# Attention to second expert layer: routing and scatters one batch sooner, last output projection moved into the first expert blocks

**Profiler page.** The page is one execution under the profiler, slowest core; times in us unless marked ns, Lnnn a source line. Parts: engine busy times, 40 slices in busy tenths (PEclk is TensorE's granted clock), DMA queues, the critical chain, the costliest instruction groups (busy, mean ns, idle before and its releaser), DMA issues. The chain is left out here.

```text
span 1821.7 us, 25350 instructions
## 1 busy us (share of the span) xinstructions
PE 1507.0 (83%) x7756; PEld 774.4 (43%) x7757; DVE 1015.0 (56%) x1708; ACT 731.0 (40%) x1158; POOL 691.8 (38%) x485
## 2 busy tenths in 40 slices
PE   5878977877856599979979989989989869999980
PEld 2333433333322366646633333433434336666660
DVE  7898888889897344235364563453364424422342
ACT  4545635645532144335423423423423225444430
POOL 4677667667645505460052110110110250416006
PEclk8898999999977799989988998988998779999995
DMA  6322111111320212131312202202202021213112
GB/s 166 116 85 80 69 70 70 47 70 70 103 74 14 87 32 80 48 94 41 86 46 65 53 15 41 54 21 34 54 22 33 10 90 30 72 51 86 40 52 75
DMA packets 105635, 111.44 MB, mean 61 GB/s; under 512 B 17858, under 2 KB 96580, under 8 KB 100932
## 3 DMA queue, kind: packets, MB, share of 16 engines
q1 hardware_dynamic: 97348, 93.41, 17.9%
q0 software_dynamic: 8192, 16.79, 3.2%
HBM read 77.39 MB, written 32.37 MB: 60 GB/s over the span
## 5 line engine op out<-in xcount | busy, mean ns | idle before, releaser
L646 POOL TENSOR_TENSOR dbu<-u,wd_sb 128x1024 f32<-128x1024 f32 x128 | 300.4, 2353 | 117.7 <-DVE h L1782 116.9
L1920 DVE TENSOR_TENSOR hid<-sg,score 128x512 f32<-128x512 f32 x156 | 107.1, 687 | 299.2 <-PE score L1308 290.4
L1250 PE MATMUL score<-hc,ident 128*128 128x512 f32 x512 | 269.3, 652 | 3.5 <-DVE gated L1759 3.5
L1782 DVE TENSOR_TENSOR_SCAN h<-bank,dbu 128x512 f32<-128x512 f32 x176 | 209.1, 1210 | 52.1 <-ACT bank L929 29.7
L929 ACT ACTIVATE bank<-dt,a_neg 128x512 f32<-128x512 f32 x176 | 119.3, 686 | 162.3 <-DVE h L1782 151.9
L704 POOL DMA_INDIRECT xnT<-sorted_y,row x96 | 90.7, 945 | 226.0 <-DMA sorted_y<-y_sb 198.2
L1325 PEld LDWEIGHTS bank<-wd_sb,hidT 128*128 128x128 f32 x1248 | 152.7, 193 | 48.2 <-issue 47.9
L1325 PE MATMUL bank<-wd_sb,hidT 128*128 x1248 | 166.5, 277 | 3.3 <-ACT hidT L960 3.3
L1308 PE MATMUL bank<-wg_sb,xgT 128*128 x312 | 166.9, 617 | 2.6 <-ACT xgT L946 2.6
L2050 DVE RECIPROCAL otn<-bank 128x512 f32<-128x512 f32 x16 | 53.7, 3358 | 197.2 <-PE bank L1556 197.2
L1308 PE MATMUL score<-wu_sb,xgT 128*128 x312 | 163.3, 606 | 0.0
(11 more groups left out here) (232 smaller groups left out, 2228.6 us busy)
## 6 DMA issues: line engine op xcount, KB each, us to landing
wd_sb<-b_rows SPq DMA_DIRECT2D x32, 1024.0 KB, 4.7
xg<-sorted_x SPq DMA_DIRECT2D x156, 64.0 KB
sorted_y<-y_sb SPq DMA_DIRECT2D x156, 64.0 KB, 1.6
qk_parts<-qk_p SPq DMA_DIRECT2D x8, 768.0 KB, 3.7
qs<-qk_parts SPq DMA_DIRECT2D x96, 64.0 KB
ks<-qk_parts SPq DMA_DIRECT2D x96, 64.0 KB
sorted_x<-zeros SPq DMA_DIRECT2D x2, 2496.0 KB, 11.5
wd_sb<-in_L_ffn_Wdown_dram SPq DMA_DIRECT2D x2, 2048.0 KB, 8.2
```

The costliest lines, as they stand in the source:

```text
L646: nc.gpsimd.tensor_tensor(dbu[:, n % 2, :, :], u[:, p, :, :], b_sb[:, n % (2 * QUAD), None, :].to_broadcast([P, J, L]), ALU.mult).then_inc ...
L1250: mm = nc.tensor.matmul(bank_y[j][:, :], ident[:, :], hc[:, q, j, :], start=(n == 0), stop=(n == NS - 1))
L1782: vec.tensor_tensor_scan(h[:, n % 2, j, :], decay[(J * n + j) % DECAYS][:, :], dbu[:, n % 2, j, :], 0.0, ALU.mult, ALU.add).then_inc(s_h, 1)
L1920: vec.tensor_tensor(hid[:, p, :], sg[:, p, :], bank[2 + p][:, :], ALU.mult).then_inc(s_hd, 1)
```

**Timings so far.**

| what | value |
|---|---|
| time, median of 3 runs | 1824.29 us (1818.15 to 1835.74) |
| profiled execution, its own time | 1823.47 us |
| its span | 1821.7 us |
| TensorE matmul busy | 1507.0 us (83%) |
| VectorE / ScalarE / GpSimd busy | 1015.0 / 731.0 / 691.8 us |
| mean granted TensorE clock | 0.903 |

**Computes.**

```python
x = x + _L0_attn_b_ref(_layernorm(x), w_qkv, b_qkv, w_out, b_out)
x = x + _L0_ffn_ref(_layernorm(x), wg, bg, Wgate, Wup, Wdown)

# attention: 16 heads of 8, n = 512
mask = (j % 32 == 0) | (abs(i - j) <= 64)
scores = where(mask, q @ k.T * scale, -inf)
out = (softmax(scores) @ v) @ w_out + b_out

# experts: 8 of them, hidden 512, the best two of each token
logits = xf @ wg.T + bg
weights = softmax(logits kept at the two best, -inf elsewhere)
for e in range(8):
    g = xf @ Wgate[e].T
    u = xf @ Wup[e].T
    out += (g * sigmoid(g) * u) @ Wdown[e].T * weights[:, e:e + 1]
```

**Modification.** Norm, router logits and routing of the first half move from step B - 2 (and after it) to step B - 3. Eight tiles of its scatters (16 of 32 indirect DMAs) are put ahead of GpSimd's work on the maxima of the last batch. The exponentials of the last batch use free parts of `xnT` in place of `wd_sb`, and `den_pick` moves into `zeros`, so the down weights are loaded once the heads of batch B - 2 are through; the first loads of sorted tokens wait for all but the last group of value sums. The second spread of denominators and the output projection of the last batch go to bank 7, inside blocks 0 and 1 of the first half, and the work of the second half in these blocks moves one block later.

```diff
--- before.py
+++ after.py
@@ -53,6 +53,7 @@
 
     STEPS_AHEAD, TILES_AHEAD = range(10, 16), 1
     ROUTE_STEPS = 34
+    TILES_BETWEEN = 8
 
     X_PARTS = ((0, 1), (1, 2), (2, 4), (4, 6), (6, 8))
 
@@ -253,7 +254,8 @@
 
         wd_flat = wd_sb[:, :, :, :].rearrange("p e c d -> p (e c d)")
         pt = [pt_own[:, i, :] for i in range(SLOTS // 2)] + [wd_flat[:, ts(i, REACH)] for i in range(SLOTS // 2)]
-        den_pick = wd_flat[:, SLOTS // 2 * REACH:SLOTS // 2 * REACH + P]
+        pt_end = pt[0:SLOTS // 2] + [xnT[:, ts(i, REACH)] for i in range(SLOTS // 2)]
+        den_pick = zeros[:, :]
 
         consts_f = qk_f[:, :, :].rearrange("p c n -> p (c n)")
         sorted_x = [nc.dram_tensor(f"sorted_x{c}", (NB * P, D), fp32).ap() for c in range(2)]
@@ -474,8 +476,11 @@
                 if k and stages[k - 1] == "ssm":
                     sp.wait_ge(s_res, B)
                 elif k:
-                    sp.wait_ge(a_res, B)
+                    sp.wait_ge(a_pv, NH * (B - 1))
                 sp.dma_start(wd_sb[:, :, :, :], ffn_down).then_inc(s_wd, 16)
+                if k and stages[k - 1] == "att":
+
+                    sp.wait_ge(a_pv, NH * B - R)
                 moe_blocks(m, 0)
                 ahead = {}
                 if stages[k + 1:k + 2] == ("att",):
@@ -494,6 +499,9 @@
                 for r in range(R):
                     loads.append((bv_str[ts(r, 32), :, :],
                                   bv.rearrange("(g r d) -> r g d", g=G, r=R)[r:r + 1].to_broadcast([32, G, DH])))
+                for c in range(2):
+                    sp.wait_ge(s_z[c], 16)
+                loads.append((den_pick, att_consts[:, 2 * BAND + L:]))
                 for dst, src in loads:
                     sp.dma_start(dst, src).then_inc(a_w, 16)
 
@@ -525,10 +533,6 @@
                     sp.dma_start(dst[at:at + DH, p, :, :], src).then_inc(a_ld[p], 16)
 
             def attention(k):
-
-                for p in range(2):
-                    sp.wait_ge(s_ys[p], 16 * OF_PARITY[p] * 2)
-                sp.dma_start(den_pick, att_consts[:, 2 * BAND + L:]).then_inc(a_w, 16)
 
                 def stack(b, p):
                     stack_store(b, p)
@@ -686,7 +690,7 @@
                 ssm_batch(B - 1, 1, False, True, along)
 
             def moe(m):
-                done = TILES_AHEAD * len(STEPS_AHEAD) if m == 0 and stages[0] == "ssm" else 0
+                done = TILES_AHEAD * len(STEPS_AHEAD) if m == 0 and stages[0] == "ssm" else TILES_BETWEEN
                 scatter(m, 0, range(done, TH))
                 scatter(m, 1, range(TH))
                 if m == 0:
@@ -748,7 +752,7 @@
                     att_split(b, p)
                     att_split_max(b, p)
 
-                pool.wait_ge(a_w, 16 * 9)
+                pool.wait_ge(a_w, 16 * 10)
                 nc.gpsimd.tensor_copy(consts_b[:, :], consts_f).then_inc(a_cst, 1)
                 att_split(0, 0)
                 gather(0, 1, range(TH // 2))
@@ -756,9 +760,14 @@
                 att_split(1, 1)
                 gather(0, 1, range(TH // 2, TH))
                 att_split_max(1, 1)
-                with pool.Fori(1, B // 2) as i:
+                with pool.Fori(1, B // 2 - 1) as i:
                     att_next(2 * i, 0)
                     att_next(2 * i + 1, 1)
+                att_next(B - 2, 0)
+                att_split(B - 1, 1)
+                if stages[-1] == "moe":
+                    scatter(stages.count("moe") - 1, 0, range(TILES_BETWEEN))
+                att_split_max(B - 1, 1)
                 if stages[-1] == "moe":
                     moe(stages.count("moe") - 1)
                     gather(stages.count("moe") - 1, 1, range(TH))
@@ -1009,7 +1018,7 @@
                 act.wait_ge(a_mp, 2 * b + 1)
                 nc.scalar.activation(m_p[:, 1, :], m_r, ACT.Copy).then_inc(a_ma, 1)
 
-            def att_exps(b, p, at_head=None):
+            def att_exps(b, p, at_head=None, slots=pt):
                 def sums(q):
                     act.wait_ge(a_pv, NH * b + 2 * R * (q + 1))
 
@@ -1028,7 +1037,7 @@
                             act.wait_ge(a_pv, NH * b + R * (g - 1))
                         nc.scalar.activation(pts[:, g % 2, :], bank[1][:, :], ACT.Exp).then_inc(a_ef, 1)
                     act.wait_ge(a_t, NH * b + h_ + 1)
-                    nc.scalar.activation(pt[h_ % SLOTS],
+                    nc.scalar.activation(slots[h_ % SLOTS],
                                          score[h_ % 2][:, :, :].rearrange("p a b -> p (a b)")[:, WINDOW:TB * BAND - WINDOW],
                                          ACT.Exp).then_inc(a_e, 1)
                     if h_ == 2 * R + 1:
@@ -1054,9 +1063,10 @@
                     m = stages[:k].count("moe")
                     along = {}
                     if early(k):
-                        along = {1: lambda: deviations(k, 1), 10: lambda: moe_exp(m, 1)}
+                        late = 1 if stages[k - 1] == "att" else 0
+                        along = {1 + late: lambda: deviations(k, 1), 10 + late: lambda: moe_exp(m, 1)}
                         for b in range(B // 2, B):
-                            along[b - B // 2 + 3] = lambda b=b: turned_over(k, b, 7)
+                            along[b - B // 2 + 3 + late] = lambda b=b: turned_over(k, b, 7)
                     moe_blocks(m, 0, along)
                     ahead = {}
                     if stages[k + 1:k + 2] == ("att",):
@@ -1085,14 +1095,16 @@
 
                     att_step(0, 0, 0)
                     att_step(1, 1, 1, True, {10: lambda: deviations_by_logs(k, 1)}, lambda: transposed(k, 1, 6))
-                    with act.Fori(1, B // 2 - 1) as i:
+                    with act.Fori(1, B // 2 - 2) as i:
                         att_step(2 * i, 0, i)
                         att_step(2 * i + 1, 1, i + 1)
+                    att_step(B - 4, 0, B // 2 - 2)
 
                     follow = k + 1 < len(stages)
-                    att_step(B - 2, 0, B // 2 - 1, False, {10: lambda: deviations_by_logs(k + 1, 0)} if follow else None,
+                    att_step(B - 3, 1, B // 2 - 1, True, {10: lambda: deviations_by_logs(k + 1, 0)} if follow else None,
                              (lambda: transposed(k + 1, 0, 6)) if follow else None)
-                    att_exps(B - 1, 1, {3: lambda: moe_exp(stages[:k].count("moe"), 0)} if follow else None)
+                    att_step(B - 2, 0, B // 2 - 1, False, {3: lambda: moe_exp(stages[:k].count("moe"), 0)} if follow else None)
+                    att_exps(B - 1, 1, None, pt_end)
 
 
         @block.tensor
@@ -1346,6 +1358,8 @@
                 pe.wait_ge(s_row, 2 * m + c + 1)
                 pe.wait_ge(s_wd, 16 * (m + 1))
                 tokens(0, 0)
+                if -1 in along:
+                    along[-1]()
                 e = experts(0)
                 for j in range(3 + 4 * groups):
                     r = (j - 3) % 4 if j >= 3 else j + 1
@@ -1370,7 +1384,7 @@
                 ps = bank[7]
                 wv = wqkv_sb[:, 2 * D:]
                 if part == 0:
-                    pe.wait_ge(a_w, 16 * 9)
+                    pe.wait_ge(a_w, 16 * 10)
                     pe.wait_ge(a_cst, 7 + 2 * R)
                     pe.wait_ge(a_xt, 1)
                     nc.tensor.matmul(ps[:, :], wqkv_sb[:, 0:D], xt[:, 0, :], start=True, stop=True).then_inc(a_q0, 1)
@@ -1463,7 +1477,7 @@
                     mm = nc.tensor.transpose(bank[0][0:NH, ts(qt, P)], mxn[:, qt, :, :].rearrange("p z m -> p (z m)"), ident[:, :])
                 mm.then_inc(a_mt, 1)
 
-            def att_heads(b, p, k, last, counts=None):
+            def att_heads(b, p, k, last, counts=None, slots=pt):
 
                 TM = TR + 3
 
@@ -1523,7 +1537,7 @@
                             h_ = R * g + r
                             mm = nc.tensor.matmul(acc[32 * r:32 * r + 2 * VA, q0 + lo:q0 + hi],
                                                   va[:, p, PAIRS * kt + q, r, VA * e:VA * (e + 2)],
-                                                  pt[h_ % SLOTS][:, BAND * kt + lo - WINDOW:BAND * kt + hi - WINDOW],
+                                                  slots[h_ % SLOTS][:, BAND * kt + lo - WINDOW:BAND * kt + hi - WINDOW],
                                                   start=False, stop=(e == 1 and kt == TB - 1), skip_group_check=True)
                     mm.then_inc(a_pv, R)
 
@@ -1541,7 +1555,7 @@
                         att_spread(b, 0, last)
                 sums(G - 1)
 
-            def att_spread(b, q, last):
+            def att_spread(b, q, last, n_bank=0):
 
                 pe.wait_ge(a_ot, PAIRS * b + q + 1)
 
@@ -1553,25 +1567,28 @@
                     pe.wait_ge(a_ma, 3 * (b + 1) + 1)
                 else:
                     pe.wait_ge(a_rd, PAIRS * b + q)
-                nc.tensor.matmul(bank[0][:, :], den_pick, ots[:, q, :], start=True, stop=True).then_inc(a_dn, 1)
-
-            def att_out(b):
```

(87 more changed lines are left out.)

**Effect.** Slower: a run takes 1.0% more time than it did.

The change made the kernel slower by about 1%: 1843.58 us median (1834.61 to 1864.25) against 1821.22 us before (1804.96 to 1835.74); ratio 1.0105, 95% interval 1.0061 to 1.0148.

A forecast was written before the change was run, and what follows sets the result against it. TensorE bound by a serial chain between attention and experts: 24.8 - 2 - 3.9 - 1 = 18 us left, plus 1 to 2 us from clock, less 2 us contention: about -18 us, 1806.0 us, range 1797 to 1816.

The forecast's parts named there:

- All later blocks and the closing gathers are unchanged and follow the start: Expert blocks after the first ones, and the final gathers: same cost as before, only starting earlier; no loss counted.
- The serial stretch: Last value sums to first expert transpose: 24.8 us of serial work, of which 18 us would be gained.
- the projection in block 1: Output projection moved inside block 1 of the first half: still costs TensorE 3.9 us at full clock.
- the wait for `hid` behind the reciprocal: Block 0: the reciprocal of 3.36 us stands in VectorE's way, costing perhaps 1 us.
- Contention with the loads of k: Heads of batch B - 2: sixteen scatters and routing slow the loads of k that scores wait for; 2 us taken off.
- The strongest way to end slower: Attention: scatters and routing delay q and k loads, half-clock stretches grow in two steps; 1832 us; slower by over 1%: 0.05.

The follow-up runs named there:

- the three other runs: Changed kernel with two more ScalarE blocks written out, 1808.62 us; changed kernel with Silu's table loaded, 1806.15 us; the former with the projection put back, 1809.93 us.

**Why the prediction was wrong.**

It said 1806.0 us, with about 18 us gained between attention and the experts and all later blocks unchanged. Measured were 1843.58 us, against 1821.22 us before.

- **Main cause of the outcome.** The change moved the second half's work one block later, and with it ScalarE's Exp of the routing, from block 10 to block 11. Block 11 is the last one written out ahead of ScalarE's loop. Before, the Silu of block 11 stood between Exp and loop, so the loop was entered with Silu's table; now it is entered with Exp's, and each of its 13 turns has two table loads of 1.28 us. From the down matmul of block 11 to that of block 38 it took 86.4 us before and 121.1 us after: 34.7 us lost, about 28 us of it at full clock (13 turns, 2.2 us each) and about 7 us in four turns in which the granted clock dropped to 0.50 behind TensorE's wait. The late Exp alone, put into the kernel before, took it from 1823.01 to 1853.6 us; loading Silu's table once behind the Exp in the changed kernel took it to 1806.15 us.
- **The step that failed** is "All later blocks and the closing gathers are unchanged and follow the start". The lines of the loop are the same, but what ran was not: they show 26 loads in 13 turns with Exp's table at the loop's entry (the changed kernel, and the kernel before with the late Exp alone), and none with Silu's (the kernel before, and the three other runs). In the slow loops each of the 13 turns has both its loads. The diff shows the line (`10 + late`), and the trace of the kernel before shows what to ask, just ahead of the loop:

```profile
1543.78 1.28 ACT L793 ACT_TABLE_LOAD   x1
1545.08 0.22 ACT L793 ACTIVATE top<-top 128x16 f32<-128x16 f32 x1
1545.20 0.58 ACT L960 ACTIVATE hidT<-score 128x512 f32<-128x512 f32 x1
1545.79 1.28 ACT L953 ACT_TABLE_LOAD   x1
1547.09 0.60 ACT L953 ACTIVATE sg<-bank 128x512 f32<-128x512 f32 x1
```

A load for Exp, then a reload for Silu. "What brings the reload once the Exp is the last thing there?" was not asked. The copy to `hidT` ran without a load of its own behind either function: it follows the Exp here (1545.20 us), and Silu's table where that was loaded by hand (1537.33 us). So no need of the copy for the load ahead of it in the slow loop is shown. In the slow loop the copy begins 0.01 us behind the end of its load (1624.96 and 1626.25 us), and the next load 0.02 us behind the copy. A turn grew by 2.2 us at full clock, less than its two loads together (2.56 us).
- **The serial stretch.** The prediction took the 24.8 us between the last value sums and the first expert transpose for a chain of waits of which some 7 us would stay. That was read rightly in the main. In the execution with Silu's table loaded behind the Exp, from the end of the last value sums to the down matmul of block 0 it took 10.6 us in place of 32.7 us, 22.1 us less; the projection in block 1 took 4.2 us (3.9 forecast, at full clock), the wait for `hid` behind the reciprocal 2.8 us (1 forecast). At the last down matmul of the first half 14.1 us were left of it. One more block, which carries norm work, took 5.1 us in place of 3.6 us; where the rest went was not taken apart. With the loads out of the loop the kernel took 1806.15 us (Silu's table loaded by hand) and 1808.62 us (two more of ScalarE's blocks written out ahead of the loop), ratios of 0.9896 and 0.9914 to the kernel before. That 1806.15 us meets the forecast of 1806.0 us is in part luck: it lies 17.6 us below the kernel before, and the trace accounts for 14.1 us.
- **Contention with the loads of k** (2 us taken off) did not come: before, TensorE waited 1.51 us for `ks` ahead of the scores of the last batch; in the changed kernel no wait for `ks` is among its waits from 1250 to 1490 us. The two attention steps that the moved norm, routing and scatters fall into (batches B - 3 and B - 2) took 138.7 us before and 139.9 us in the execution with Silu's table loaded behind the Exp.
- **The strongest way to end slower** was that routing and scatters would hold up the loads of q and k, and that the stretches at half clock in attention would grow. With routing and scatters left where the change puts them and only the loads gone, the kernel was faster than before (ratio 0.9896), so that was not it.

**What to carry to other kernels.**

Where an activation function moves, look at what stands last ahead of a loop on ScalarE, and count table loads inside the loop before and after: one Exp as last activation ahead of a loop with Silu cost 35 us here, and one load by hand behind it gave them back. When work is shifted by a block, compare its new place with where the written-out blocks end. A gain that comes once, like the 14 us of this serial stretch, is lost to a cost of 2 to 3 us that a loop repeats 13 times.

**What the runs showed of the hardware.**

Attention steps (one batch each) with the same work differ by up to 10 us, and the granted clock goes with their length. In the kernel before, batches 3 and 4, from residual to residual (columns as in the table of stretches: us, PE, PEld, DVE, ACT, POOL, granted clock, DMA share, GB/s):

```profile
1159.00:1221.00 62.00, 56.68 (x466) 23.44 (x463) 29.75 (x37) 22.40 (x28) 6.25 (x5) 0.97 0.17 40
1221.00:1293.00 72.00, 65.52 (x469) 25.54 (x469) 29.80 (x38) 22.62 (x28) 6.74 (x5) 0.83 0.18 35
```

Which steps are long differs between executions: in that of the changed kernel the steps of batches 3 and 4, from 1161 to 1304 us, took 71 and 72 us at 0.84 and 0.83, and the one just before 64 us at 0.96. Lengths between the two occur: in the execution with the output projection back ahead of block 0, batches 2 to 4 took 66, 63 and 66 us at 0.92, 0.95 and 0.92. One step more at a clock of 0.83 is 10 us (72 against 62 above), so by estimate a few of them would make up the spread of one and the same kernel here (28 us with two more of ScalarE's blocks written out). What decides which step it falls on was not tried.
